# Recommendation tower: tile 2 gathered whole, eight look-ups kept for tile 3, and the look-up work moved ahead of tile 0's split

## The chip, the cores and the metric

The kernel runs on one core of a Trainium2 chip. The metric is device time in microseconds (us), the median of several executions. One further execution was profiled; all rows below are of that one. Engines are called as in the profile: PE (TensorE), DVE (VectorE), ACT (ScalarE), POOL (GpSimd) and SP (SyncE, which here only starts transfers).

## The reference

512 samples, 39 embedding tables of 16 floats a row. A gathered 512x39x16 tensor goes through two layers of pairwise products, and a small three-layer network ends it.

```python
e = jnp.stack([tbl_0[ids[:, 0]], ..., tbl_38[ids[:, 38]]], axis=1)      # 512 x 39 x 16
Xi = X0 = e; res = []
for W in (W0, W1):                     # (39*39, 128), (39*128, 128)
    z = einsum('bmd,bnd->bdmn', X0, Xi).reshape(512, 16, -1)
    Xi = einsum('bdp,po->bod', z, W)
    res.append(Xi)
h = concatenate([concatenate(res, 1).sum(-1), dense_ctx], 1)
h = maximum(h @ W_top1 + b_top1, 0); h = maximum(h @ W_top2 + b_top2, 0)
return h @ W_top3
```

19 of the tables have 1000 or 1250 rows, the others 12,500 or 125,000.

## The kernel before

The 512 samples are four tiles of 128. A tile's features (128x39x16) must lie in `feat` before its work starts; `feat` has two halves, so tile 2 takes tile 0's place and tile 3 tile 1's. The tables are ordered by size, so that positions 0 to 18 are the small ones.

There are two ways into `feat`. **Gathered:** POOL issues one indirect DMA for a table and a tile (`indirect_dma_start`, L368), in the order of tiles. **Looked up:** the small tables lie in SBUF as blocks of 125 rows. PE turns the ids of a tile (`turn_ids`, L843, four tables a job), ACT copies them out (`take_ids`, L465), DVE compares all ids with the row numbers of a block (`match`, L692), which gives a one-hot matrix, and PE multiplies that with the block (`look_up`, L858, 48 columns a table). ACT then puts the sums into `feat` (`embed`, L488 and L489). `LOOKS` says how many tables of each tile are looked up: 19, 19, 10, 10. They go in four calls: call 0 has the 8 tables of 1000 rows for tiles 0 and 1 (8 blocks), call 1 their 11 tables of 1250 rows (10 blocks), call 2 the 8 tables for tiles 2 and 3 (8 blocks), call 3 two tables of 1250 rows for tiles 2 and 3 (10 blocks, 4 of them ahead of tile 0's split and 6 behind it).

A tile's features are then split into three bf16 parts (`rest_hi` L667 and `rest_mid` L674 on DVE, `keep_top` L501 and `keep_next` L507 on ACT, in three groups of tables set by `CUTS`), and turned by PE (`turn_x`, L879), which ACT and DVE copy to `xs`. Then a loop of 112 steps begins, 28 a tile, with seven product terms to each chunk of 512 columns: DVE makes a product (`multiply`, L756), ACT rounds it (`round_z`, L555), DVE takes the remainder (`rest_z`, L766), PE multiplies with the first weights (`layer1`, L929 to L936, which counts the semaphore `l1_used` by one a step). The second layer (`g_block` L961, `layer2` L978) runs beside it. Tile 1's split stands at steps 8, 14 and 19, tile 2's at steps 37, 44 and 50.

Each engine runs its own list in written order, with waits on semaphores. On DVE it is: calls 0 and 1 of the comparisons, the sum of the first weights (L717), calls 2 and 3 up to block 3, tile 0's split, the weights' split (`split_w0`, L700 to L706), the six blocks left of call 3, the loop. On PE, `keep_warm` (L1043) puts 128x512 multiplications whose result nobody reads ahead of `turn_x` (9 of them), ahead of the loop (2), and in steps 0 to 4 (2 each). `zero_diag` (L527) is zeroing work on ACT.

POOL's list is paced. The first 8 gathers are free, the next 12 of tile 0 wait for look-ups (`FREE_FIRST`), and from gather 20 on (tile 1) gather `sent` waits for `BETWEEN * (sent - 13)` look-ups, from gather 30 on for `l1_used`, one step a gather. The first gather of tiles 2 and 3 also waits until the tile whose place it takes has been turned and copied (`lined`).

## Time and profile before

| | |
|---|---|
| median of 3 executions | 268.96 us (266.72 to 269.84) |
| profiled execution | 269.64 us, of which 267.8 us from its first to its last instruction |
| busy: PE, DVE, ACT, POOL | 228.4 us, 182.6 us, 172.4 us, 105.3 us |
| mean granted TensorE clock | 0.93 |
| gathers | 98 |

Times in the rows are from the start of the 267.8 us; the other 1.84 us of the profiled execution lie around them. A row of the timeline is: start, duration, engine, line, operation, output<-input, shape, count, and in brackets how long the engine had been idle before it and what ended that. Rows of the same kind that touch are merged. The records of PE carry modelled ends, and a few are missing.

### The profile page before, as it was taken

Reading aid. Unit: us, or ns where it says so; the run is one execution under the profiler, and the core shown is the slowest. Engines: PE = TensorE matmul, PEld = TensorE weight load, DVE = VectorE, ACT = ScalarE, POOL = GpSimd, SP = SyncE. Lnnn points to the kernel's source line nnn. Section 1 sums busy time; section 2 is a strip of 40 time slices with the busy share of each in tenths; the row PEclk is TensorE's granted clock in tenths of the full one; section 3 lists DMA queues with packets and bytes.
Section 4 is the critical chain, followed back from the end, with each engine's and each line's share of the span. In section 5 each row is a group of like instructions: output and inputs, shape, how many; then the busy total and the mean of one; then the engine's idle time right before and its main releaser. Section 6 shows DMA issues by size and latency. Waiting matters only on the chain.

```text
span 267.8 us, 4953 instructions
## 1 busy us (share of the span) xinstructions
PE 228.4 (85%) x1821; PEld 169.0 (63%) x1821; DVE 182.6 (68%) x308; ACT 172.4 (64%) x303; POOL 105.3 (39%) x102
## 2 busy tenths in 40 slices
PE   4578746958794999679979996999999999999996
PEld 4467634514462565357757765776776787777795
DVE  1448944699796198989777799877789869624001
ACT  4675761277775479587878698688876766557102
POOL 4758875506675276675756665500000000000000
PEclk9979955699798699979999997999999999999999
DMA  5900000004945022001003100000310000000000
GB/s 175 224 12 6 7 9 7 3 23 92 269 116 163 2 70 43 5 11 29 9 4 81 32 5 4 5 5 0 81 21 0 2 0 0 4 0 0 2 0 0
DMA packets 21743, 10.19 MB, mean 38 GB/s; under 512 B 11368, under 2 KB 20605, under 8 KB 21720
## 3 DMA queue, kind: packets, MB, share of 16 engines
q1 hardware_dynamic: 18584, 9.08, 13.7%
q0 software_dynamic: 3136, 0.81, 2.8%
q8 instruction: 14, 0.23, 0.4%
q14 instruction: 9, 0.07, 0.1%
HBM read 8.57 MB, written 1.31 MB: 37 GB/s over the span
## 4 chain that ended last, share of the span: by engine, by line
PE 71%; issue 10%; ACT 8%; DVE 7%; another core or an unknown queue 2%; DMA 1%; DVEq 0%; SPq 0%; ACTq 0%
PE s_bank L978 14%; PE g_bank L961 8%; PE l_bank L934 7%; PE l_bank L936 6%; PE l_bank L935 6%; PE b_bank L914 3%; PE l_bank L942 3%; PE l_bank L858 2%; PE b_bank L858 2%; PE turn_bank L901 2%; ACT z_hi L555 2%; DVE z L756 2%; PE turn_bank L879 2%; PE l_bank L929 2%
## 5 line engine op out<-in xcount | busy, mean ns | idle before, releaser
L368 POOL DMA_INDIRECT feat<-tbl,ids_sb x98 | 105.0, 1072 | 68.2 <-PE l_bank L936 29.8
L756 DVE TENSOR_TENSOR z<-factors,b_bank 128x512 f32<-128x512 f32 x88 | 60.0, 682 | 18.6 <-ACT factors L447 13.3
L555 ACT ACTIVATE z_hi<-z 128x512 fp32r<-128x512 f32 x104 | 63.6, 631 | 7.3 <-PE l_bank L936 2.8
L766 DVE TENSOR_TENSOR z_lo<-z,z_hi 128x512 fp32r<-128x512 f32 x88 | 60.2, 684 | 4.1 <-ACT z_hi L555 4.0
L978 PE MATMUL s_bank<-g,w_sb 128*128 128x128 f32 x312 | 49.6, 287 | 2.4 <-ACT g L564 2.4
L978 PEld LDWEIGHTS s_bank<-g,w_sb 128*128 128x128 f32 x312 | 44.0, 196 | 8.4 <-issue 5.0
L934 PE MATMUL l_bank<-z_hi,w_hi 128*128 128x512 f32 x88 | 46.1, 524 | 0.0
L564 ACT ACTIVATE g<-g_bank 128x640 f32<-128x640 f32 x32 | 22.5, 704 | 25.6 <-PE g_bank L961 21.3
L936 PE MATMUL l_bank<-z_hi,w_lo 128*128 128x512 f32 x88 | 35.8, 407 | 0.0
L935 PE MATMUL l_bank<-z_lo,w_hi 128*128 128x512 f32 x88 | 35.5, 403 | 0.0
L961 PE MATMUL g_bank<-diag,xit 64*128 64x160 f32 x256 | 26.7, 328 | 1.5 <-ACT g L564 1.4
L961 PEld LDWEIGHTS g_bank<-diag,xit 64*128 64x128 f32 x256 | 18.8, 190 | 12.8 <-issue 9.7
L447 ACT ACTIVATE factors<-turn_bank 128x512 f32<-128x512 f32 x30 | 17.9, 596 | 7.8 <-PE turn_bank L901 6.3
L914 PE MATMUL b_bank<-xs,sel 117*128 117x512 bf16 x48 | 19.2, 400 | 1.4 <-DVE direct_z L756 0.8
L934 PEld LDWEIGHTS l_bank<-z_hi,w_hi 128*128 128x128 f32 x88 | 17.7, 201 | 4.0 <-issue 3.2
L936 PEld LDWEIGHTS l_bank<-z_hi,w_lo 128*128 128x128 f32 x88 | 17.1, 195 | 4.0
L901 PE MATMUL turn_bank<-xs,sel 117*128 117x512 bf16 x30 | 11.8, 393 | 9.0 <-ACT factors L447 8.4
L935 PEld LDWEIGHTS l_bank<-z_lo,w_hi 128*128 128x128 f32 x88 | 17.5, 199 | 1.3 <-issue 0.5
L587 ACT ACTIVATE g<-b_bank,bt_sb 128x384 f32<-128x384 f32 (+1 forms) x8 | 3.7, 474 | 15.7 <-PE b_bank L1019 11.0
L914 PEld LDWEIGHTS b_bank<-xs,sel 117*128 117x128 bf16 x48 | 4.8, 100 | 14.0 <-issue 10.1
L436 ACT ACTIVATE xs<-turn_bank 117x1024 bf16<-117x1024 bf16 (+2 forms) x8 | 7.3, 916 | 7.2 <-PE turn_bank L879 4.8
L507 ACT ACTIVATE parts<-rest 128x352 bf16<-128x352 bf16 (+8 forms) x12 | 6.7, 558 | 8.0 <-DVE rest L667 8.0
(180 smaller groups left out, 332.9 us busy)
## 6 DMA issues: line engine op xcount, KB each, us to landing
w_sb<-w SPq DMA_DIRECT2D x3, 832.0 KB
feat<-tbl,ids_sb POOLq DMA_INDIRECT x98
lines<-line SPq DMA_DIRECT2D x4, 320.0 KB, 2.2
diag<-lines SPq DMA_DIRECT2D x32, 40.0 KB
wt_sb<-wt SPq DMA_DIRECT2D x2, 512.0 KB
g<-small SPq DMA_DIRECT2D x1, 770.0 KB
g<-small SPq DMA_DIRECT2D x1, 448.0 KB
w0p<-w_pair SPq DMA_DIRECT2D x1, 448.0 KB
```

What stands on the lines that cost most here:

```text
L368: nc.gpsimd.indirect_dma_start(feat[:, bt % 2, n * D:(n + 1) * D], None, tables[order[n]], bass.IndirectOffsetOnAxis(ids_sb[:, bt, order[n ...
L447: nc.scalar.activation(factors[:, i % F_RING, "ab".index(name), :], turn_banks[k], ACT.Copy).then_inc(turn_taken[k], 1)
L555: nc.scalar.activation(z_hi[:, s % RING, :], z[:, at, :], ACT.Copy).then_inc(rounded, 1)
L564: nc.scalar.activation(to.rearrange("p m (k q) -> p m k q", k=2), g_bank[:, :, 0:GS * HB * GW].rearrange("p k (q m) -> p m k q", m=GW), AC ...
L756: nc.vector.tensor_tensor(target, one, other, ALU.mult).then_inc(product, 1)
L766: nc.vector.tensor_sub(low[rows, s % RING, :], z[rows, SPLITS[s] % Z_RING, :], z_hi[rows, s % RING, :].bitcast(f32)).then_inc(remainder, 1)
L914: nc.tensor.matmul(b_bank[q % B_RING][:], sel[:, j, :], columns(*divmod(i, CPT)), start=True, stop=True).then_inc(selected, 1)
L934: nc.tensor.matmul(bank[:], w0_hi[:, t, :], z_hi[:, t, :], start=u == 0, stop=False)
L935: nc.tensor.matmul(bank[:], w0_hi[:, t, :], z_lo[:, t, :], start=False, stop=False)
L936: nc.tensor.matmul(bank[:], w0_lo[:, t, :], z_hi[:, t, :], start=False, stop=False).then_inc(l1_used, 1)
L961: last = nc.tensor.matmul(g_banks[h][:, q * HB * GW:(q + 1) * HB * GW], xit[rows, i % 2, r * P:(r + 1) * P], diag[rows, bt % 2, c * SUBS + ...
L978: last = nc.tensor.matmul(s2_bank[:, 0:P], w1_sb[:, order[m], :], g[:, bt % 2, m, :], start=m == 0, stop=m == F - 1)
```

## The change

`LOOKS` becomes 19, 19, 0, 8. Tile 2 is gathered in full (39 gathers). For tile 3 the 8 tables of 1000 rows are looked up, in one call (now call 2) that has tile 3 alone, so a comparison has 1024 elements a partition. Call 3 and its two tables are gone, and with them 4 of the 16 jobs of `turn_ids`. The one-hot matrices of call 2 lie in `z` and `wt2_sb`, eight of them, so that no comparison waits for a free one. All eight blocks are done ahead of tile 0's split (`LATE_FROM` = 8), the weights' split too, and nothing of the look-up follows the split. ACT rounds the weights before it embeds tile 0, and embeds tile 1 after tile 0's split. The 20 gathers of tile 1 (20 to 39) wait for nothing; those of tiles 2 and 3 (39 and 31) keep the pace of `l1_used` from gather 40 on, at 7 steps to 8 gathers. `keep_warm` ahead of the loop writes another bank and waits for tile 0's embedding only.

```diff
-LOOKS = [19, 19, 10, 10]
+LOOKS = [19, 19, 0, 8]
-MATCH_RING = [4, 4, 5, 3]
-BETWEEN, BETWEEN_FROM = 2, 13
-LATE_FROM = 4
+LATE_FROM = 8
-PACED_FROM = 30
+PACED_FROM = 40
+PACE = (7, 8)
-EMBED_AT = [8, SPT + 2]
+EMBED_AT = [10, SPT + 2]
...
-    looks = [(0, *classes[0]), (0, *classes[1]), (2, *classes[0]), (2, classes[1][0], LOOKS[2])]
-    look_class = [0, 1, 0, 1]
+    looks = [((0, 1), *classes[0]), ((0, 1), *classes[1])]
+    late = tuple(t for t in range(2, TILES) if LOOKS[t])
+    if late:
+        looks.append((late, 0, LOOKS[late[0]]))
+    look_class = [0, 1, 0][:len(looks)]
...
-                        if bt and sent < PACED_FROM:
-                            pool.wait_ge(looked_up, BETWEEN * (sent - BETWEEN_FROM))
                         if bt and sent >= PACED_FROM:
-                            pool.wait_ge(l1_used, sent - PACED_FROM + 1)
+                            pool.wait_ge(l1_used, (sent - PACED_FROM) * PACE[0] // PACE[1] + 1)
...
             act.wait_ge(zero_src, 1)
             zero_diag(0)
-            embed(0)
-            keep_top(0, 0)
-            embed(1)
             zero_diag(1)
             act.wait_ge(w0_summed, 1)
             nc.scalar.activation(w0_hi[:], w0p[:], ACT.Copy).then_inc(w0_rounded, 1)
+            embed(0)
+            keep_top(0, 0)
             keep_next(0, 0)
             for k in range(1, len(groups[0])):
                 keep_top(0, k)
                 keep_next(0, k)
+            embed(1)
...
-            for k in range(len(looks)):
-                match(k, 0, look_blocks[k] if k < 3 else LATE_FROM)
-                if k == 1:
-                    dve.wait_ge(w0_in, 32)
-                    nc.vector.tensor_add(w0p[:], w0p[:], w0m).then_inc(w0_summed, 1)
+            for k in range(2):
+                match(k, 0, look_blocks[k])
+            dve.wait_ge(w0_in, 32)
+            nc.vector.tensor_add(w0p[:], w0p[:], w0m).then_inc(w0_summed, 1)
+            if late:
+                match(2, 0, LATE_FROM)
+            split_w0()
             for k in range(len(groups[0])):
                 rest_hi(0, k)
                 rest_mid(0, k)
...
-            split_w0()
-            match(3, LATE_FROM, look_blocks[3])
+            if late:
+                match(2, LATE_FROM, look_blocks[2])
             take_x(0, CB, chunk0_taken)
...
-            look_up(2, 0, look_blocks[2])
-            look_up(3, 0, LATE_FROM)
+            if late:
+                look_up(2, 0, LATE_FROM)
             pe.wait_ge(consts_in, 32)
-            pe.wait_ge(embedded, 4)
-            keep_warm(WARM[0])
+            pe.wait_ge(embedded, embeds[0])
+            keep_warm(WARM[0], b_bank[0])
             for k in range(XJ):
                 turn_x(0, k)
-            look_up(3, LATE_FROM, look_blocks[3])
-            keep_warm(WARM[1])
+            if late:
+                look_up(2, LATE_FROM, look_blocks[2])
+            keep_warm(WARM[1], b_bank[0])
+            pe.wait_ge(embedded, embeds[1])
             fill_factor("a", 0)
```

On DVE, from the sum of the weights to tile 0's split (the names are the outputs and inputs of a comparison; `rest` and `parts` are the split, `w0_lo` and `w0_rest` the weights' split). Before:

```order
L717 TENSOR_TENSOR w0p<-w0p,xit 128x896 [waits w0_in]
L692 TENSOR_SCALAR w1_sb<-wt1_sb,numbers 125x2048 [waits looked_up,ids_taken]
L692 TENSOR_SCALAR w1_sb<-wt1_sb,numbers 125x2048 x3
L692 TENSOR_SCALAR wt2_sb<-wt1_sb,numbers 125x2048
L692 TENSOR_SCALAR w1_sb<-wt1_sb,numbers 125x2048 [waits looked_up] x3
L692 TENSOR_SCALAR w1_sb<-g,numbers 125x512 [waits looked_up,ids_taken]
L692 TENSOR_SCALAR w1_sb<-g,numbers 125x512 x2
L692 TENSOR_SCALAR w1_sb<-g,numbers 125x512 [waits looked_up]
L667 TENSOR_TENSOR rest<-feat 128x304 [waits embedded]
```

and now:

```order
L721 TENSOR_TENSOR w0p<-w0p,xit 128x896 [waits w0_in]
L697 TENSOR_SCALAR z<-wt1_sb,numbers 125x1024 [waits looked_up,ids_taken]
L697 TENSOR_SCALAR z<-wt1_sb,numbers 125x1024 x5
L697 TENSOR_SCALAR wt2_sb<-wt1_sb,numbers 125x1024 x2
L705 TENSOR_TENSOR w0_lo<-w0p,w0_hi 128x896 [waits w0_rounded]
L707 TENSOR_SCALAR w0_rest<-w0_hi,numbers 128x128
L711 SCALAR_TENSOR_TENSOR w0_rest<-w0_lo,numbers,w0_rest 128x128 [waits w0_split,w0_summed]
L672 TENSOR_TENSOR rest<-feat 128x304 [waits embedded]
```

Eight comparisons of 2048 elements became eight of 1024 with one wait at their head, the four of 512 (and, behind the split, six more) went, and the weights' split moved ahead of tile 0's split.

On PE, from call 3's last block ahead of the split to the loop's first selection (`turn_bank<-id,parts` is `turn_x`, `l_bank<-sel` is `keep_warm`). Before:

```order
L858 MATMUL g_bank<-g,w_sb 128x48 x2
L858 MATMUL s_bank<-g,w_sb 128x48 x2
L1043 MATMUL l_bank<-sel 128x512 x9
L879 MATMUL turn_bank<-id,parts 117x128 x8
L879 MATMUL g_bank<-id,parts 117x128 x8
...
L1043 MATMUL l_bank<-sel 128x512 x2
L901 MATMUL l_bank<-xs,sel 128x512
```

and now:

```order
L867 MATMUL s_bank<-g,z 128x48 x48
L867 MATMUL s_bank<-g,wt_sb 128x48 x16
L1052 MATMUL b_bank<-sel 128x512 x9
L888 MATMUL turn_bank<-id,parts 117x128 x8
L888 MATMUL g_bank<-id,parts 117x128 x8
L1052 MATMUL b_bank<-sel 128x512 x2
L910 MATMUL l_bank<-xs,sel 128x512
```

The 144 multiplications of 48 columns between call 1 and `keep_warm` became 64, and the 24 between `turn_x` and the loop are gone.

On POOL, tile 1's gathers 8 to 11. Before:

```order
L368 DMA feat<-tbl_38,ids_sb 128x16 [waits looked_up]
L368 DMA feat<-tbl_0,ids_sb 128x16 [waits looked_up]
L368 DMA feat<-tbl_6,ids_sb 128x16 [waits l1_used]
L368 DMA feat<-tbl_12,ids_sb 128x16 [waits l1_used]
L368 DMA feat<-tbl_15,ids_sb 128x16 [waits l1_used]
```

and now:

```order
L373 DMA feat<-tbl_38,ids_sb 128x16
L373 DMA feat<-tbl_0,ids_sb 128x16
L373 DMA feat<-tbl_6,ids_sb 128x16
L373 DMA feat<-tbl_12,ids_sb 128x16
L373 DMA feat<-tbl_15,ids_sb 128x16
```

None of tile 1's gathers waits any more.

## Rows read from the trace of the kernel before

**Rows 1.** The page: busy time, then forty slices with clock and DMA.

```profile
PE 228.4 (85%) x1821; PEld 169.0 (63%) x1821; DVE 182.6 (68%) x308; ACT 172.4 (64%) x303; POOL 105.3 (39%) x102
...
PEclk9979955699798699979999997999999999999999
```

**Rows 2.** Stages by windows: stretch, length, busy time (count) of each engine, clock, DMA.

```profile
20.20:31.40 11.20, 9.60 (x278) 8.81 (x276) 9.96 (x12) 6.51 (x9) 9.37 (x7) 1.00 0.06 7
31.40:34.90 3.50, 2.29 (x59) 1.93 (x59) 3.39 (x6) 3.43 (x10) 2.89 (x3) 0.92 0.06 9
34.90:41.30 6.40, 1.91 (x27) 1.36 (x25) 2.77 (x7) 2.82 (x3) 4.04 (x5) 0.50 0.06 6
41.30:45.20 3.90, 2.64 (x58) 2.38 (x57) 0.45 (x3) 0.00 (x0) 2.00 (x3) 0.50 0.04 8
54.10:62.00 7.90, 5.23 (x22) 2.33 (x22) 7.90 (x14) 6.24 (x12) 0.49 (x1) 1.00 0.11 43
```

**Rows 3.** Timeline of DVE, from call 1's fifth comparison to the loop.

```profile
24.71 2.70 DVE L692 TENSOR_SCALAR w_sb<-factors,numbers 125x2816 bf16<-125x2816 int16 x3 [0.94 <-PE l_bank L858]
...
28.40 1.83 DVE L692 TENSOR_SCALAR w_sb<-factors,numbers 125x2816 bf16<-125x2816 int16 x2
30.16 1.08 DVE L717 TENSOR_TENSOR w0p<-w0p,xit 128x896 f32<-128x896 f32 x1
31.51 2.75 DVE L692 TENSOR_SCALAR w_sb<-wt_sb,numbers 125x2048 bf16<-125x2048 int16 x4 [0.27 <-PE l_bank L858]
...
39.92 0.75 DVE L692 TENSOR_SCALAR w_sb<-wt_sb,numbers 125x2048 bf16<-125x2048 int16 x1 [3.63 <-remote]
40.59 0.87 DVE L692 TENSOR_SCALAR w_sb<-g,numbers 125x512 bf16<-125x512 int16 x3
44.91 0.35 DVE L692 TENSOR_SCALAR w_sb<-g,numbers 125x512 bf16<-125x512 int16 x1 [3.45 <-PE s_bank L858]
45.18 0.47 DVE L667 TENSOR_TENSOR rest<-feat 128x304 f32<-128x304 f32 x1
...
47.52 0.31 DVE L674 TENSOR_TENSOR parts<-rest 128x80 bf16<-128x80 f32 x1
47.75 1.09 DVE L700 TENSOR_TENSOR w_lo<-w0p,w_hi 128x896 fp32r<-128x896 f32 x1
...
49.15 0.35 DVE L706 SCALAR_TENSOR_TENSOR w_rest<-w_lo,numbers,w_rest 128x128 fp32r<-128x128 f32 x1
...
52.20 0.42 DVE L724 COPY xs<-g_bank 117x256 bf16<-117x256 bf16 x1
...
54.13 0.68 DVE L756 TENSOR_TENSOR z<-factors,b_bank 128x512 f32<-128x512 f32 x1
```

**Rows 4.** Timeline of ACT in the same stretch: embedding, zeroing, the weights' rounding.

```profile
27.07 2.43 ACT L527 ACTIVATE diag<-z 128x1280 f32<-128x1280 f32 x2
31.44 0.34 ACT L488 ACTIVATE feat<-b_bank 128x144 bf16<-128x144 f32 x1 [1.94 <-PE l_bank L858]
...
32.15 0.55 ACT L489 ACTIVATE feat<-b_bank 128x320 uint8<-128x320 f32 x1
...
34.43 2.45 ACT L527 ACTIVATE diag<-z 128x1280 f32<-128x1280 f32 x2
36.74 0.98 ACT L538 ACTIVATE w_hi<-w0p 128x896 fp32r<-128x896 f32 x1
```

**Rows 5.** The chain of waits, asked for 28 to 54 us: start, length, what.

```profile
45.66 3.84 PE l_bank L1043 x9
49.50 0.85 PE turn_bank L879 x8
50.35 0.85 PE g_bank L879 x8
...
52.62 0.43 PE l_bank L1043 x2
53.05 0.22 PE l_bank L901
```

**Rows 6.** Timeline of POOL: tile 0's last gather, then tile 1's.

```profile
30.66 1.72 POOL L368 DMA_INDIRECT feat<-tbl,ids_sb  x1 [0.30 <-PE l_bank L858]
...
34.05 1.02 POOL L368 DMA_INDIRECT feat<-tbl,ids_sb  x1 [0.30 <-issue]
35.38 1.03 POOL L368 DMA_INDIRECT feat<-tbl,ids_sb  x1 [0.30 <-issue]
```

**Rows 7.** All gathers, by line: shortest, median and longest of one, in ns.

```profile
L368 POOL DMA_INDIRECT feat<-tbl,ids_sb x98: 942/947/1888, 3.0 to 172.7; - x98
```

**Rows 8.** The page: the same gathers, busy time and mean, idle time before them.

```profile
L368 POOL DMA_INDIRECT feat<-tbl,ids_sb x98 | 105.0, 1072 | 68.2 <-PE l_bank L936 29.8
```

**Rows 9.** Timeline of DVE in the loop: the first group of tile 2's split.

```profile
109.27 0.52 DVE L667 TENSOR_TENSOR rest<-feat 128x352 f32<-128x352 f32 x1
```
**Rows 10.** Timeline of ACT at step 8: tile 2's embedding, then tile 1's split.

```profile
62.23 0.34 ACT L488 ACTIVATE feat<-g_bank 128x160 bf16<-128x160 f32 x1
62.43 0.52 ACT L489 ACTIVATE feat<-g_bank 128x320 uint8<-128x320 f32 x1
62.80 0.93 ACT L501 ACTIVATE parts<-feat 128x416 bf16<-128x416 bf16 x1
```

More of the change, by code:

```diff
@@ L136, in build @@
     ids_jobs += [(t, j) for t in range(2, TILES) for j in range(len(ids_groups[t]))]
-    ids_done = [4, 2 * len(ids_groups[0]), len(ids_jobs), len(ids_jobs)]
+    ids_done = [4, 2 * len(ids_groups[0]), len(ids_jobs)]
     groups = [list(zip([0] + cuts, cuts + [F])) for cuts in CUTS]
-    looks = [(0, *classes[0]), (0, *classes[1]), (2, *classes[0]), (2, classes[1][0], LOOKS[2])]
-    look_class = [0, 1, 0, 1]
+    looks = [((0, 1), *classes[0]), ((0, 1), *classes[1])]
+    late = tuple(t for t in range(2, TILES) if LOOKS[t])
+    if late:
+        assert all(LOOKS[t] == LOOKS[late[0]] for t in late)
+        looks.append((late, 0, LOOKS[late[0]]))
+    look_class = [0, 1, 0][:len(looks)]
+    embeds = [sum(len(banks) for banks in ((0, 0), (0, 0), *((0,) if LOOKS[q] else () for q in range(2, TILES)))[:t + 1])
+              for t in range(TILES)]
     look_blocks = [class_blocks[k] for k in look_class]
@@ L599, in _ @@
                 for t, at in zip((2, 3), EMBED_AT):
-                    if s == at:
+                    if s == at and t in late:
                         embed(t)
@@ L1055, in _ @@
             look_up(0, 2, look_blocks[0])
-            for job in range(ids_done[1], 14):
+            middle = (ids_done[1] + len(ids_jobs) + 1) // 2
+            for job in range(ids_done[1], middle):
                 turn_ids(job)
@@ L1059, in _ @@
             look_up(1, 0, 3)
-            for job in range(14, len(ids_jobs)):
+            for job in range(middle, len(ids_jobs)):
                 turn_ids(job)
@@ L1099, in _ @@
                 if s < LAG:
-                    keep_warm(WARM[2])
+                    keep_warm(WARM[2], l1_bank[0])
                 if LAG <= s < STEPS + LAG:
```

56 lines of the change are left out of this document (30 added, 26 removed).

## The prediction

> **What bounds the kernel now.** I read the page first. No engine is busy all the time, but PE is at 85%, and its clock line has its low digits in the first third [rows 1]. So I split the span at the points where the work changes [rows 2]. From 20.20 to 31.40 DVE is busy 9.96 of 11.20 us: the comparisons of call 1 set the pace. From 31.40 to 45.20, 13.8 us, only the look-ups of tiles 2 and 3 are on the way, and no engine is full: from 34.90 PE issues 27 multiplications in 6.40 us and then DVE is busy 0.45 of 3.90 us. ACT does nothing useful from 37.72 (36.74 + 0.98) on [rows 4]. Tile 0's features were complete long before: its embedding ended at 32.70 (32.15 + 0.55) [rows 4], and yet DVE's first instruction of tile 0's split stands at 45.18, behind the comparisons [rows 3]. From there the chain of waits runs through 9 multiplications of `keep_warm` (3.84 us), `turn_x` (from 49.50), more look-ups, two more of `keep_warm`, the first fill at 53.05 [rows 5], and the loop's first product at 54.13 [rows 3]. The loop is a chain of its own, of 112 steps, so whatever moves the 54.13 moves the end, if the loop finds all it needs. The work until 54.13 is serial and costs a fifth of the span; the change edits just that.
>
> **The change, part by part.** I rebuild the time until the loop along two lists, DVE's and PE's, and take the later.
>
> DVE up to the end of call 1 is the same. The gap of 0.94 us ahead of the fifth comparison of call 1 [rows 3] comes from PE, which had four more id jobs to do around that place; with them gone it may go. So the sum of the weights ends at 31.24 (30.16 + 1.08) or at 30.3; I keep both.
>
> The comparisons of the new call 2 have 1024 elements, which no row has. Four of 2048 take 2.75 us, 0.69 each, and three of 512 take 0.87 us, 0.29 each [rows 3]; 1024 lies between these, and on a line between them at 0.42. Eight are 3.4 us (bounds 2.3 and 5.5), none waits for a buffer, and they end at 33.7 to 34.6. The weights' split took 1.75 us (47.75 to 49.50) [rows 3]; now it stands on the path, and ends at 35.4 to 36.4. It waits for ACT's rounding, 0.98 us, which waits for the sum and for two pairs of `zero_diag`, 2.43 and 2.45 us from 27.07 on [rows 4]: 31.95, and rounded at 32.9, in time. Tile 0's embedding follows it on ACT, 1.26 us (31.44 to 32.70), done at 34.2, in time too. Tile 0's split took 2.65 us (45.18 to 47.83) [rows 3]; it ends at 38.1 to 39.0. Here the removed things are the 3.63 and 3.45 us that DVE stood idle among the comparisons, the four comparisons of 512 and half of each of the eight.
>
> PE has 64 multiplications after call 1 where it had 144. At call 1 the way from the last comparison (its end 30.23, 28.40 + 1.83) to ACT's embedding behind the last look-up (31.44) is 1.2 us [rows 3, 4]. So the look-ups end 1.2 us behind 33.7 to 34.6, at 34.9 to 35.8. Then 9 of `keep_warm` at the low clock, 3.84 us [rows 5], give 38.7 to 39.6. That is later than DVE's list by 0.6 us, so PE sets `turn_x`: I take 39.2, against 49.50 before. **The first term is 10.3 us.**
>
> From `turn_x` to the loop's first product it took 4.63 us (49.50 to 54.13). Now the 24 look-ups between are gone: two halves of `turn_x` at 0.85 and two of `keep_warm` at the low clock (9 took 3.84, so 0.85) are 2.55 us until the first fill, where it was 3.55 (49.50 to 53.05) [rows 5]. **The second term is 1.0 us.** What could be later: DVE's copy of `xs`, 0.42 us behind the 1.70 of `turn_x`, is not; tile 1's embedding, now behind the split on ACT (39.1 + 1.26 = 40.4) and ahead of ACT's copy of `xs`, is not, since the fill is due at 41.75. Against it, before the clock was back at full at the fill (0.22 us for it [rows 5]), and now it may still be low, two fills at twice the length: **0.4 us back.** In all 10.3 + 1.0 - 0.4 = 10.9 us, the loop begins at 43.2.
>
> In the loop I cost everything at nothing. ACT loses tile 2's embedding, 0.34 and 0.52 us at step 8 [rows 10], but from 54.10 to 62.00 DVE is the full engine (7.90 of 7.90) [rows 2]; the gain there is between nothing and 0.8. The split of tiles 2 and 3 has the same shapes. POOL issues 110 gathers where it issued 98; the cover for them is its idle time, 68.2 us in all [rows 8]. Two places can lose it. Tile 0's last gather ends at 35.07 (34.05 + 1.02) [rows 6], while DVE needs it ahead of the last 0.56 us of the split, at 37.5 to 38.5: 2.4 us for the data to land, and that is the tightest margin. The other is tile 2, below.
>
> The sum against the profiled execution: 269.64 - 10.9 = 258.7 us. The median shown is 0.68 us below that execution, so 258.1 us.
>
> **The rivals.** *A slow spell of PE comes along.* The 27 multiplications in 6.40 us, at a clock of 0.50, are not explained by their size: right behind them 58 take 3.90 us at the same clock [rows 2]. If the spell belongs to its time or to the place in PE's list behind it, it falls on `keep_warm` and `turn_x`, 25 instructions which take 5.5 us anyway, and costs little. If it begins earlier, inside the 64 look-ups, it costs what it costs now beyond their own pace, up to 5 us; and a late last gather of tile 0 has a price of the same kind. I take 3.5 us: 261.6, range 260.5 to 264. Chance 0.17.
>
> *More is gained.* If PE's clock, which fell from 1.00 to 0.50 behind call 1 [rows 2], doesn't fall or is back sooner, since fewer comparisons hold PE up, 9 of `keep_warm` take 2.0 us and DVE's list decides: 38.1, and the fills are at full clock: 1.1 + 0.4 + 0.4 us and the 0.8 of step 8 give up to 2.7 us more, 255.4 to 257. Chance 0.15.
>
> *The gathers hold up the loop: slower than before.* Tile 2 now needs 22 gathers for the first group of its split, not 12, and POOL gets to them only behind tile 1's 20. That is 42 gathers, one after another from 35.38 [rows 6]. They are due at tile 2's first split, 109.27 before [rows 9], 98.4 with the loop 10.9 us earlier. At the mean of all gathers, 1.07 us [rows 8] and 0.30 between two, they end at 92.9, 5.5 us ahead. It decides from (98.4 - 35.4) / 42 = 1.50 us a gather on; to lose the whole gain and 1% more, 13.6 us, each must take 1.82 us. Gathers of 1.72 us stand beside comparisons [rows 6] and the longest is 1.89 [rows 7], so the price exists, but the median is 0.95 [rows 7], and with 1.25 us a gather they end at 87.9. Slower than before by over 1%, near 272: chance 0.03; a loss of part of the gain by this way, 261 to 266, another 0.04.
>
> That neighbourhood has a rule in the Trainium skill, "SBUF — State Buffer", section "Who interferes with whom": a VectorE `tensor_scalar` in a two-port mode and GpSimd shut each other out of a port pair for the whole instruction, while `tensor_tensor` has no such mode. By that rule the gathers beside the comparisons are the slow ones and those beside the loop's products the fast ones, which the trace bears out (1.72 us at 30.66 between comparisons, a median of 0.95); it would put the end of the 42 gathers at 87.9.
>
> *The change does not do what it says.* If the loop, not its start, were the bound, by w1's or tile 1's arrival at an absolute time, the loop would stretch by what the start gives. Nothing in it waits for absolute time: SP's transfers wait for `lined` and `l1_used`, which move along. Within 1% of before: 0.04.
>
> **How the numbers follow.** A measurement here can tell about 1%, 2.7 us, from no change. The forecast's own case, 257 to 260.5, has 0.57; more gained 0.15; the spell 0.17; the gathers in part 0.04; same 0.04; slower 0.03. Faster by over 1% is 0.93. The range runs from 255 (the DVE end of both lists with 0.8 from step 8) to 264.5 (the spell at 5 us beyond the forecast, with the 0.94 us of call 1 not given back). Since all terms are of one stage of one execution, I don't make it narrower.
>
> **What the profile after should show.** The eight comparisons of 1024 elements near 0.42 us a piece, starting near 31, with no idle time among them; the first row of tile 0's split near 36, not 45; `turn_x` near 39; the first product near 43; POOL without a pause from 15 us to about 60, tile 2's twenty-second gather by 93; and from the first product to the end 213.6 us, as before (267.8 - 54.1). If the last number has grown, the gathers or the clock took it. If the first product stands at 46 or later, it was the spell or tile 0's last gather.

## The result, and the profile after

The changed kernel takes 281.39 us (median of 10 runs, 277.31 to 284.89) against 269.36 us (10 runs) for the kernel before. The ratio is 1.038, 95% interval 1.033 to 1.044: **slower by 3.8%**, where 258.1 us and a gain were forecast. The profiled execution took 288.14 us, its span is 286.3 us. It is one of the longer ones, so its totals are some us above the typical, and I lean on a stage only where the experiments repeat it.

I read the stages first, with the cuts at the first product (42.42) and at three later products. Windows of the changed kernel; columns as in [rows 2]:

```profile
20.20:31.40 11.20, 8.93 (x270) 8.06 (x270) 11.07 (x16) 7.55 (x8) 9.37 (x7) 1.00 0.05 7
31.40:34.90 3.50, 3.38 (x55) 2.14 (x56) 3.39 (x9) 2.23 (x6) 3.19 (x2) 1.00 0.06 9
34.90:41.30 6.40, 3.56 (x24) 2.07 (x23) 3.10 (x8) 3.75 (x10) 4.88 (x6) 0.81 0.06 6
42.42:46.30 3.88, 2.72 (x11) 0.91 (x11) 3.88 (x8) 2.61 (x5) 2.96 (x4) 1.00 0.07 8
46.30:59.70 13.40, 4.19 (x16) 2.48 (x16) 4.43 (x9) 4.54 (x9) 10.28 (x11) 0.86 0.61 145
59.70:72.20 12.50, 4.52 (x9) 2.13 (x9) 5.83 (x9) 3.41 (x5) 8.19 (x8) 0.50 0.20 48
```

The start is as forecast. The loop is not. The window of 13.40 us is steps 4 to 7 and the next one, 12.50 us, steps 8 to 11. In them PE, DVE and ACT are all idle most of the time; the one engine that works is POOL, with 11 gathers in 13.40 us. DVE's timeline of the changed kernel shows both halves: the comparisons, the weights' split and tile 0's split without a hole (beside [rows 3]), then the loop with two holes.

```profile
29.05 1.08 DVE L721 TENSOR_TENSOR w0p<-w0p,xit 128x896 f32<-128x896 f32 x1
30.05 2.46 DVE L697 TENSOR_SCALAR z<-wt_sb,numbers 125x1024 bf16<-125x1024 int16 x6
32.42 0.87 DVE L697 TENSOR_SCALAR wt_sb<-wt_sb,numbers 125x1024 bf16<-125x1024 int16 x2
33.22 1.08 DVE L705 TENSOR_TENSOR w_lo<-w0p,w_hi 128x896 fp32r<-128x896 f32 x1
...
37.73 0.24 DVE L672 TENSOR_TENSOR rest<-feat 128x80 f32<-128x80 f32 x1 [0.65 <-DMA feat<-tbl,ids_sb]
...
42.42 0.68 DVE L763 TENSOR_TENSOR z<-factors,b_bank 128x512 f32<-128x512 f32 x1
...
51.84 0.69 DVE L773 TENSOR_TENSOR z_lo<-z,z_hi 128x512 fp32r<-128x512 f32 x1
59.66 0.69 DVE L763 TENSOR_TENSOR direct_z<-factors,b_bank 128x512 f32<-128x512 f32 x1 [7.14 <-remote]
...
71.01 0.69 DVE L763 TENSOR_TENSOR direct_z<-factors,b_bank 128x512 f32<-128x512 f32 x1 [6.40 <-remote]
```

What do the two late products wait for? By the code for `l1_used`, PE's count of finished steps of layer 1. The profile can't name a releaser ("remote"), because the matmul that should have released them ended long before by its record. The trace's events of that semaphore fit: it is counted up at 56.82 and 59.64, ACT goes on at 56.91 and DVE at 59.66, while the last matmuls that count it are recorded as ended at 51.30 and 51.98. So PE's results arrive late, and not the gathered data: the only wait of DVE's split for a gather is the 0.65 us at 37.73. The list of waits of the changed kernel (engine, line, waited for: total, times, longest) has these waits of DVE, and ACT's for the same count:

```profile
DVE direct_z L763 <- remote: 17.6, 3, 7.1
ACT z_hi L560 <- remote: 16.7, 2, 9.9
```

POOL in the same stretch runs without a pause until 66.5, one gather every 1.25 us; the timeline of POOL in the changed kernel:

```profile
54.94 0.94 POOL L373 DMA_INDIRECT feat<-tbl,ids_sb  x1 [0.30 <-issue]
56.19 0.95 POOL L373 DMA_INDIRECT feat<-tbl,ids_sb  x1 [0.30 <-issue]
...
65.57 0.95 POOL L373 DMA_INDIRECT feat<-tbl,ids_sb  x1 [0.30 <-issue]
68.37 0.95 POOL L373 DMA_INDIRECT feat<-tbl,ids_sb  x1 [1.85 <-remote]
```

From the first product to the end it is 243.9 us (286.3 - 42.4) where before had 213.6. So 11.7 us were gained and some 30 lost in this execution, about 24 in the median one. The change lets three suspects loose. Theory 1: POOL's ten last gathers of tile 1, which no longer wait for the loop's steps (`PACED_FROM` 30 to 40). Theory 2: the transfers of the diagonals and of w1 (DMA share 0.61 in the window of 13.40 us), which now start earlier. Theory 3: twelve gathers more in the loop.

### The profile page after: what moved, and what is told of

Same layout as the page of the kernel before. It is cut to its first block, busy times and chain, and to the rows that moved or that the text cites. A ratio compares the mean times of both kernels' runs of the same rounds, so it can differ in the third digit from the quotient of the medians.

```text
span 286.3 us, 4691 instructions
## 1 busy us (share of the span) xinstructions
PE 228.6 (80%) x1693; PEld 167.6 (59%) x1693; DVE 178.5 (62%) x298; ACT 170.3 (59%) x297; POOL 118.3 (41%) x114
## 4 chain that ended last, share of the span: by engine, by line
PE 60%; ACT 13%; another core or an unknown queue 11%; issue 9%; DVE 4%; DMA 1%; POOL 1%; ACTq 0%; DVEq 0%; SPq 0%
PE s_bank L987 13%; PE g_bank L970 7%; PE l_bank L943 6%; PE l_bank L945 6%; PE l_bank L944 6%; ACT z_hi L560 4%; PE l_bank L951 3%; PE b_bank L923 2%; PE l_bank L938 2%; PE l_bank L867 2%; PE turn_bank L910 2%; PE turn_bank L888 2%; ACT factors L452 2%; PE l_bank L941 1%
## 5 line engine op out<-in xcount | busy, mean ns | idle before, releaser
L373 POOL DMA_INDIRECT feat<-tbl,ids_sb x110 | 118.1, 1073 | 59.9 <-issue 24.2
L987 PEld LDWEIGHTS s_bank<-g,w_sb 128*128 128x128 f32 x312 | 44.3, 197 | 10.1 <-issue 6.8
L943 PE MATMUL l_bank<-z_hi,w_hi 128*128 128x512 f32 x88 | 47.7, 542 | 0.0
L945 PE MATMUL l_bank<-z_hi,w_lo 128*128 128x512 f32 x88 | 36.9, 419 | 0.0
L944 PE MATMUL l_bank<-z_lo,w_hi 128*128 128x512 f32 x88 | 36.5, 415 | 0.0
L923 PE MATMUL b_bank<-xs,sel 117*128 117x512 bf16 x48 | 19.9, 415 | 9.6 <-DVE direct_z L763 8.4
L943 PEld LDWEIGHTS l_bank<-z_hi,w_hi 128*128 128x128 f32 x88 | 18.4, 209 | 4.5 <-issue 3.2
L763 DVE TENSOR_TENSOR direct_z<-factors,b_bank 128x512 f32<-128x512 f32 x8 | 5.5, 685 | 24.8 <-remote 17.6
L945 PEld LDWEIGHTS l_bank<-z_hi,w_lo 128*128 128x128 f32 x88 | 17.7, 202 | 4.2
L944 PEld LDWEIGHTS l_bank<-z_lo,w_hi 128*128 128x128 f32 x88 | 18.3, 208 | 1.4 <-issue 0.5
L888 PE MATMUL turn_bank<-id,parts 128*117 128x128 bf16 x56 | 5.4, 251 | 13.5 <-ACT parts L512 6.7
L583 ACT ACTIVATE xit<-l_bank 128x512 f32<-128x512 f32 x16 | 9.6, 597 | 8.2 <-remote 6.3
```

The lines of the kernel that those rows point to most:

```text
L373: nc.gpsimd.indirect_dma_start(feat[:, bt % 2, n * D:(n + 1) * D], None, tables[order[n]], bass.IndirectOffsetOnAxis(ids_sb[:, bt, order[n ...
L763: nc.vector.tensor_tensor(target, one, other, ALU.mult).then_inc(product, 1)
L923: nc.tensor.matmul(b_bank[q % B_RING][:], sel[:, j, :], columns(*divmod(i, CPT)), start=True, stop=True).then_inc(selected, 1)
L943: nc.tensor.matmul(bank[:], w0_hi[:, t, :], z_hi[:, t, :], start=u == 0, stop=False)
L944: nc.tensor.matmul(bank[:], w0_hi[:, t, :], z_lo[:, t, :], start=False, stop=False)
L945: nc.tensor.matmul(bank[:], w0_lo[:, t, :], z_hi[:, t, :], start=False, stop=False).then_inc(l1_used, 1)
```

## The experiments

Ratios are to the kernel before, run beside each variant on the same chip, where its median was 264.4 to 266.0 us. Lengths of stages are of one profiled execution each. Names that begin with a_ are variants of the changed kernel, those with b_ of the kernel before.

### First: which of the three

**a_hold10** gives back one thing, the wait of tile 1's last ten gathers:

```diff
-PACED_FROM = 40
+PACED_FROM = 30
```

> The changed kernel, with the last ten gathers of tile 1 held back again, one for each step of the loop, as they were before the change (all later ones move along by ten). Theory 1 (the twenty gathers of tile 1 in one unbroken row, which now runs on to 66.5 us, beside the loop's first steps, the diagonals and w1, hold up PE, so that steps 3 to 8 take 18 us): that stall goes, and the time is 257 to 264 us. Theory 2 (the transfers of the diagonals and of w1 start 11 us earlier and fill the queues by themselves): no more than 5 us is gained, 276 to 282 us. Theory 3 (12 gathers more in the loop are too many for it): 276 to 282 us as well, with the stalls spread over the loop.

264.17 us, ratio 0.998 (0.991 to 1.005). That is 4.0% less than the changed kernel's 1.038, some 10.8 us, and the stretch of steps 4 to 7 is 4.9 us instead of 13.4. Theory 1 holds for the largest piece, though just outside its range; but the gain of the start is still missing, so it isn't all.

**b_free10** does the reverse to the kernel before:

```diff
-                        if bt and sent >= PACED_FROM:
+                        if bt > 1:
                             pool.wait_ge(l1_used, sent - PACED_FROM + 1)
```

> The kernel before the change, with one edit: the last ten gathers of tile 1 don't wait for the loop's steps, so that they run in one row as far as they go. Theory 1 (the unbroken row into the loop's first steps is what costs): slower than before by 5 to 15 us, with PE idle between 50 and 70 us. Theories 2 and 3 (transfers of w1, or the number of gathers in the loop): within 1% of before, since neither is touched.

269.16 us, ratio 1.015 (1.007 to 1.023): slower, but by 3.9 us, less than expected. Here only eight gathers were left when the loop began at 52.9, and steps 4 to 7 took 7.2 us, not 4.2. That suggests that the length of the row matters, not only that there is one.

**a_w1_late**:

```diff
-                if i < W1_PIECES:
-                    if i == 0:
+                if 1 <= i <= W1_PIECES:
+                    if i == 1:
                         sp.wait_ge(looked_up, first_match[-1])
-                    m = slice(i * F // W1_PIECES, (i + 1) * F // W1_PIECES)
+                    m = slice((i - 1) * F // W1_PIECES, i * F // W1_PIECES)
```

> The changed kernel, with each of the three pieces of w1 asked for one chunk (7 steps) later. Theory 2 (w1 and the diagonals together, at 49 to 75 us, hold up the loop): most of the stall at 50 to 70 us goes, 262 to 270 us. Theory 1 (the row of gathers does it alone): within 1% of the changed kernel, 278 to 283 us, and the three pieces of w1 then take about 7 us each, as before the change, where one took 20 us.

277.85 us, ratio 1.047 (1.037 to 1.056): no better than the changed kernel. Its profile is plainer than the time. The first stall stands between the products of steps 7 and 8 (53.8 and 60.2 us), and w1's first piece is asked for only as it ends:

```profile
60.11 24.03 SPq L424 DMA_DIRECT2D w_sb<-w  x3
```

So w1 is not needed for the stall, and theory 2 falls as far as w1 goes; the diagonals were not moved. The first product came at 46.4 here, with the changed kernel's instructions ahead of it, where that had 42.42: starts differ by some us from one execution to the next.

**a_less10**:

```diff
-                    for n in range(max(lo, LOOKS[bt]), hi):
+                    for n in range(max(lo, 10 if bt == 2 else LOOKS[bt]), hi):
...
```

> The changed kernel without the first ten gathers of tile 2 (columns 0 to 9 of tile 2 are then not its own features, so this part of the result is left out); tile 2 has 29 gathers as before the change, and later gathers wait for earlier steps by ten. Theory 3 (too many gathers in the loop): 4 to 12 us less than the changed kernel. Theories 1 and 2: the stall at 50 to 70 us stays, and the time is within 1% of the changed kernel or 1 to 3 us less.

276.14 us, ratio 1.030 (1.019 to 1.041): at most a few us better, and steps 4 to 7 took 18.8 us here, with 13 gathers in them. The stall at the loop's begin is not a matter of tile 2's number of gathers. (Ten columns of tile 2 are left out of the result here, as are the missing features in every variant below that leaves gathers out.)

### Second: what the gathers cost in all

**a_none23** and **b_none23** issue none of the gathers of tiles 2 and 3:

```diff
-            for bt in range(TILES):
+            for bt in range(2):
...
-                if hi > LOOKS[bt]:
+                if bt < 2 and hi > LOOKS[bt]:
```

> The kernel of a_hold10 without any gather of tiles 2 and 3 (their gathered features are left out; the work on them is the same). Theory 3 (each gather that POOL issues beside the loop costs the loop time, and the change has 12 more of them there): steps 8 to 68 take, as in b_none23, 10 us or more less than the 100.0 us of the kernel before, and the two kernels' loops are then equal within 2 us, so that this kernel is ahead of b_none23 by the 10 to 12 us of its start. Theory 4 (something else in the loop is slower after the change, such as the clock or the order of instructions): its steps 8 to 68 stay behind those of b_none23 by some 8 us.

> The kernel before the change without any gather of tiles 2 and 3 (their gathered features are left out), as the base line for a_none23. Theory 3: faster than the kernel before by 0.3 to 0.8 us for each of the 58 gathers, 15 to 45 us at most. Theory 4: gathers cost the loop nothing, within 1% of before.

a_none23: 247.21 us, ratio 0.930 (0.922 to 0.939). b_none23: 257.29 us, ratio 0.969 (0.959 to 0.978). They differ by 10.1 us, which is the gain of the start, **whole**. From the first product to the end they take 206.0 and 207.0 us (profiled executions). So the loop itself is untouched by the change; what differs are POOL's gathers beside it. In before 58 gathers of tiles 2 and 3 cost the loop 6.6 us (213.6 - 207.0), in a_hold10 70 of them cost 17.7 (223.7 - 206.0). That is no price for a gather: twelve more cost 11 us. Theory 4 falls, and of theory 3 it is left open what the price depends on. These sizes come from one execution each; by the ratios the gathers cost some 8 us in before (1.000 less 0.969) and 18 in a_hold10 (0.998 less 0.930), 10 us more.

**b_more12** puts twelve gathers more into the kernel before, behind the first twelve of tile 2:

```diff
                         sent += 1
+                        if bt == 2 and n < 22:
+                            nc.gpsimd.indirect_dma_start(
+                                extra[:, (n - 10) * D:(n - 9) * D], None, tables[order[n - 10]],
+                                bass.IndirectOffsetOnAxis(ids_sb[:, bt, order[n - 10]:order[n - 10] + 1], 0)
+                            ).then_inc(extra_in, 16)
```

> The kernel before the change, with twelve gathers more for tile 2, each right behind one of its first twelve and into memory that nobody reads. Theory 3: the time grows by what a gather costs the loop, 0.4 to 0.8 us each, 5 to 10 us, 270 to 276. Theory 4: within 1% of before.

280.34 us, ratio 1.055 (1.043 to 1.066), 14.4 us for twelve gathers, more than expected. Nobody waits for them, and DVE's splits wait for no gather in its profile. The loss sits at steps 24 to 35.

**a_look88** takes eight gathers out again: `LOOKS = [19, 19, 8, 8]` in a_hold10.

> The kernel of a_hold10 with 8 tables of tile 2 looked up as well, so that call 2 compares 2048 elements again, and 8 gathers fewer are in the loop (102 in all, 98 before, 110 after). Theory 3: the loop gains 5 us or more on a_hold10 and the start loses 2 to 4: 260 us, first product near 45. Theory 4: slower than a_hold10 by 2 to 4 us, 267 us.

278.0 us, ratio 1.052 (1.043 to 1.061): against both theories as written. Its loop is shorter, 218.0 us for 223.7, but its first product comes at 57.0, not at 45. Windows of a_look88, PE alone (stretch, length, busy (count), clock, DMA), show where:

```profile
36.00:40.00 4.00, 2.29 (x46) 0.82 0.09 10
40.00:44.00 4.00, 1.60 (x23) 0.50 0.07 6
44.00:48.00 4.00, 1.36 (x18) 0.50 0.08 6
48.00:52.00 4.00, 3.16 (x44) 0.50 0.02 2
```

PE does 18 to 23 multiplications in 4 us while POOL gathers in a row, and 44 in the next 4 us, at the same clock of 0.50: POOL's row ended at 47.6. The timeline of PE in a_look88 shows that it goes on in small groups, with idle time between them for which the profile names no releaser ("issue"):

```profile
43.10 0.32 PE L867 MATMUL g_bank<-g,z 125*128 125x48 bf16 x4 [1.06 <-issue]
43.83 0.24 PE L867 MATMUL g_bank<-g,z 125*128 125x48 bf16 x2 [0.41 <-issue]
```

This looks like the slow spell of [rows 2] (27 in 6.40 us), which the prediction left unexplained.

### Third: is it the gather, its number or its density

**b_pool12**: in each of b_more12's twelve places three memsets of 128x384 on POOL in place of the gather.

```diff
+                        if bt == 2 and n < 22:
+                            for j in range(3):
+                                if n > 10 or j:
+                                    pool.wait_ge(extra_in, 3 * (n - 10) + j)
+                                nc.gpsimd.memset(extra[:], 0.0).then_inc(extra_in, 1)
```

> The kernel before the change, with POOL kept busy in place of the twelve more gathers of b_more12: at each of the twelve places three memsets of 128x384 elements in a buffer that nobody reads, some 1.3 us. If POOL at work is what holds up the others (its access to SBUF, or the other gathers coming later), the time grows as in b_more12, by 10 us or more. If it is the gather itself, within 1% of before, up to 3 us slower.

275.36 us, ratio 1.032 (1.025 to 1.039), so neither answer as written. The time alone misleads; the stages tell it. Beside the memsets POOL is as full as before, but the gathers start 2.5 us apart (timeline of POOL in b_pool12):

```profile
87.40 0.95 POOL L370 DMA_INDIRECT feat<-tbl,ids_sb  x1 [0.15 <-issue]
88.36 1.39 POOL L379 MEMSET extra<- 128x384 f32 x3
89.90 0.95 POOL L370 DMA_INDIRECT feat<-tbl,ids_sb  x1 [0.16 <-issue]
```

and steps 24 to 27 take 6.1 us with PE and its clock full, exactly as in b_none23, which has no gather there. The windows of these four steps, one kernel each (columns as in [rows 2]): b_pool12,

```profile
85.00:91.10 6.10, 6.10 (x39) 3.82 (x37) 3.61 (x7) 4.55 (x8) 5.55 (x10) 1.00 0.12 19
```

b_none23,

```profile
84.70:90.80 6.10, 6.10 (x39) 3.82 (x37) 3.62 (x7) 4.54 (x8) 0.00 (x0) 1.00 0.10 21
```

the kernel before,

```profile
85.20:95.60 10.40, 9.15 (x40) 5.79 (x41) 3.66 (x7) 5.57 (x9) 4.03 (x5) 0.67 0.03 3
```

and b_more12:

```profile
84.30:100.40 16.10, 9.03 (x43) 5.93 (x44) 3.78 (x7) 5.60 (x10) 10.20 (x12) 0.68 0.06 6
```

Same work, 39 to 43 multiplications: 6.1 us with gathers 2.5 us apart or none, 10.4 behind a row of six gathers that start 1.2 to 1.5 us apart (76.5 to 83.0 us), 16.1 where such a row goes on to 89.8 us. What b_pool12 loses comes at two later places. The 3.8 us at steps 36 to 39 are late data: the memsets have put tile 2's gathers back, and its first split waits for them. DVE has no releaser here, but ACT's part of the same split names it (timelines of DVE and of ACT in b_pool12):

```profile
107.71 0.58 DVE L674 TENSOR_TENSOR rest<-feat 128x352 f32<-128x352 f32 x1 [3.69 <-issue]
107.70 0.81 ACT L508 ACTIVATE parts<-feat 128x352 bf16<-128x352 bf16 x1 [3.62 <-DMA feat<-tbl,ids_sb]
```

The 7.1 us at steps 44 to 47 have 1.2 us of late data in them, and one wait of 6.30 us whose releaser is "remote" again and which ends at 129.18. That one stands in the row with which POOL makes up for its delay, from 107.7 us on. POOL being at work costs nothing beyond the delay of its own gathers; a row of gathers does cost, but not from its first gather on: twelve of this row had started before the wait began.

**b_plain12**: an ordinary transfer of 128 rows of 64 bytes from POOL's queue in each of the twelve places.

```diff
-                            nc.gpsimd.indirect_dma_start(
...
+                            nc.gpsimd.dma_start(extra[:, (n - 10) * D:(n - 9) * D],
+                                                tables[order[30]][0:P, :]).then_inc(extra_in, 16)
```

> The kernel before the change, with twelve ordinary transfers from POOL's queue in place of the twelve more gathers of b_more12, each of the same 128 rows of 64 bytes, but from addresses that are known and not looked up row by row. If the small packets or the queue are what costs, 10 us or more slower than before, as b_more12. If it is the row-by-row part of an indirect transfer, within 1% of before.

269.16 us, ratio 1.010 (1.006 to 1.014), 2.6 us instead of 14.4, and again no loss in steps 24 to 39, but 5.6 us at steps 48 to 51, where nine gathers catch up (and a wait for late data, 2.3 us, at steps 44 to 47). It is not just packets of that size from that queue; but since the ordinary transfers also keep the gathers 1.8 us and more apart, it isn't a clean test of the indirect part.

**b_late12**: the twelve gathers behind all others, each with a wait for one more step.

```diff
+            for n in range(12):
+                pool.wait_ge(l1_used, 70 + n)
+                nc.gpsimd.indirect_dma_start(
+                    extra[:, n * D:(n + 1) * D], None, tables[order[n]],
+                    bass.IndirectOffsetOnAxis(ids_sb[:, 2, order[n]:order[n] + 1], 0)
+                ).then_inc(extra_in, 16)
```

> The kernel before the change, with the twelve more gathers of b_more12, but behind all others and one for each step of the loop, steps 70 to 81, where POOL is idle. If the number of gathers is what costs, 10 us or more slower than before, as b_more12. If it is their density (gathers without a pause between them), within 1% of before: at most 0.2 us each.

266.47 us, ratio 0.994 (0.981 to 1.007). The same twelve gathers that cost 14.4 us in a row cost nothing that can be measured when they start 1.4 to 2.8 us apart. Place and density change together here, but b_pool12 changed the density alone in the old place. **It is the density**, with two limits. Up to step 70 this kernel has the instructions of the kernel before, and yet steps 24 to 27 lost 1.1 us in its profile where before lost 4.2, with five gathers in each: the price of a given row differs by some 3 us between executions. And six gathers 1.25 us apart in steps 8 to 11 of b_none23 cost nothing (5.8 us, for 5.7 in b_only0 without them); there DVE is the full engine, and PE has 2.3 us of idle time in 5.80.

**b_only0** looks at the time ahead of the loop: only tile 0's gathers are left (`for bt in range(1)`, and one memset for tile 1's columns).

> The kernel before the change, with the twenty gathers of tile 0 alone (those of tiles 1 to 3 are left out, and tile 1's columns are set to zero by one memset). If gathers in a row also hold up PE ahead of the loop, where 27 multiplications took 6.40 us at 34.9 to 41.3, that stretch shrinks to 2 to 3 us and the first product comes at 47 to 50 us, not at 54; the loop takes 206 us as without the gathers of tiles 2 and 3. If the slow stretch has another cause, the first product stays at 53 to 54 us.

251.41 us median, with the first product at 46.4, even a little sooner than expected, and a loop of 201.0 us, where 206 was expected. The window of the slow spell in b_only0, beside the third row of [rows 2]:

```profile
34.90:41.30 6.40, 5.92 (x93) 4.38 (x94) 5.46 (x14) 4.82 (x8) 0.04 (x1) 0.59 0.04 4
```

93 multiplications for 27, with POOL nearly silent.

### Fourth: can a pause save it

Each of these puts one memset behind a gather, or three in the last. I had counted on 1.67 us between two gathers with one memset (1.25 + 0.42); the timelines show 1.55, and 2.5 with three.

```diff
                         sent += 1
+                        if sent > 30:
+                            for _ in range(1):
+                                if spaces:
+                                    pool.wait_ge(spaced, spaces)
+                                nc.gpsimd.memset(spacer[:], 0.0).then_inc(spaced, 1)
+                                spaces += 1
```

**b_space**, in the kernel before:

> The kernel before the change, with one memset of 128x384 elements (0.42 us) on POOL behind each gather from the thirty-first on, so that two gathers start no less than 1.67 us apart in the loop, where 1.25 was the least. If short rows of gathers are what the loop of before loses by (213.6 us where it is 207.0 without gathers), the loop takes 208 to 211 us and the kernel is 1 to 2% faster. If only long rows cost, it stays within 1%. If 1.67 us apart is no better than 1.25, it is the same or a little slower.

266.73 us, ratio 1.010 (1.003 to 1.018). From step 4 to 47 its loop is within 1 us of the loop without gathers at every stage of four steps (steps 24 to 27 lose nothing), then it waits for late data, 9.4 us in three waits. So the pause cures the one loss and brings another.

**a_space**, in a_hold10:

> The kernel of a_hold10 with such a memset behind each gather from the thirty-first on. With 80 gathers due in the loop, tile 2's twenty-second is due some 50 us after the first product and is the thirty-second of them, which at 1.67 us apart is 53 us. If a pause of this length is enough, the loop loses 3 to 6 us by late gathers in place of 17.7: 252 to 257 us. If not, within 1% of a_hold10 (264 us).

275.26 us, ratio 1.040 (1.030 to 1.051). Steps 8 to 35 lose nothing, and then this, in DVE's timeline of a_space:

```profile
92.30 0.69 DVE L781 TENSOR_TENSOR z_lo<-z,z_hi 128x512 fp32r<-128x512 f32 x1
103.06 0.52 DVE L680 TENSOR_TENSOR rest<-feat 128x352 f32<-128x352 f32 x1 [10.07 <-DMA feat<-tbl,ids_sb]
```

Tile 2's twenty-second gather was issued by 101.5. All waits of its splits for gathers together are 25.7 us, as much as the loop takes beyond that of a_none23 (230.6 for 206.0): with this pause nothing but late data is left.

**a_space88**, in a_look88, with `PACED_FROM = 26`:

> The kernel of a_look88 (8 tables of tile 2 looked up too, 102 gathers) with the memset behind each gather from the twenty-seventh on, and with fourteen gathers of tile 1, not ten, held back for the loop's steps. If the row of gathers ahead of the loop held up the look-ups of call 2 (23 multiplications in 4 us, 44 once POOL paused), the first product comes at 46 to 50 us, not at 57, the loop takes 209 to 213 us, and the kernel is the fastest so far, 255 to 262 us. If not, the first product stays near 57: 268 to 275 us.

279.49 us, ratio 1.059 (1.050 to 1.067); first product at 51.5, 5.5 us sooner than in a_look88, and 19.7 us of waits for late gathers.

**b_gap1**, three memsets behind each of tile 1's first ten gathers in the kernel before:

> The kernel before the change, with three memsets (1.39 us) behind each of the first ten gathers of tile 1, which start at about 30 us and run beside the look-ups of calls 2 and 3, so that they start 2.5 us apart. If the row of gathers is what slows PE there (27 multiplications in 6.40 us), the stretch shrinks and the first product comes at 47 to 51 us, with 2 to 6 us off the time. If not, the first product stays at 53 to 54 us and the time within 1%.

267.31 us, ratio 1.011 (1.002 to 1.020), first product at 53.9: the stretch changed, the start did not. The window 34.90 to 41.30 has 116 multiplications, not 27, but the spell stands earlier, at 20.20 to 31.40, 148 where [rows 2] has 278. Up to 30 us b_gap1 doesn't differ from the kernel before in a single instruction, and b_space and b_late12, alike there too, have 153 and 151. So the spell ahead of the loop moves from execution to execution, and these spaced gathers came too late for it. What makes it is not shown: beside an early spell only tile 0's gathers have run, but b_only0, which has them all, has none in its profile (278 and 93 multiplications in the two windows), and its four times spread over 5.5 us.

### Last: the row alone

**a_free_none** is a_none23 with `PACED_FROM = 40`, nothing else.

> The kernel of a_none23 (no gathers of tiles 2 and 3, their features left out), with the last ten gathers of tile 1 not held back, as in the changed kernel: 15 gathers then follow one another from the first product on. If the row delays PE's results, the loop's steps 0 to 12 take 4 to 12 us longer than the 14.1 us of a_none23, with no wait for gathered data, and the time is 251 to 259 us. If a row as short as this does nothing and only the transfers of later tiles did, within 1% of a_none23 (247 us).

258.19 us, ratio 0.975 (0.963 to 0.986), 11.0 us more than a_none23. Steps 4 to 7 in a_free_none,

```profile
45.80:59.80 14.00, 4.19 (x16) 2.48 (x16) 4.36 (x9) 4.54 (x9) 10.65 (x12) 0.81 0.66 152
```

and in a_none23:

```profile
46.10:50.50 4.40, 2.91 (x12) 1.75 (x13) 4.36 (x8) 3.13 (x7) 2.17 (x3) 1.00 0.29 84
```

14.0 for 4.4 us, with DVE busy 4.36 in both, no gather of a later tile, and no late data (one wait of 0.7 us in the whole span). Nor is it the loading of code: the profile's transfers named "instruction" are one in each of the two stretches, 0.65 us at 50.1 in a_free_none and 0.58 us at 50.4 in a_none23. DVE's timeline in a_free_none has the hole in one piece, and it ends where the last gather but one of the row does (58.86 + 0.94):

```profile
59.80 0.69 DVE L763 TENSOR_TENSOR direct_z<-factors,b_bank 128x512 f32<-128x512 f32 x1 [9.64 <-issue]
```

**a_cut** is a_hold10 with smaller first pieces of tile 2 and fewer gathers for each step:

```diff
-CUTS = [[19, 34], [26, 33], [22, 31], [22, 31]]
+CUTS = [[19, 34], [26, 33], [14, 26], [22, 31]]
-PACE = (7, 8)
+PACE = (9, 10)
```

> The kernel of a_hold10 with tile 2's features split in pieces of 14, 12 and 13, not 22, 9 and 8, and the gathers of the loop at nine for ten steps, not seven for eight, so that they stand slightly closer to one for each step. If pacing alone decides, less than the 17.7 us that a_hold10 loses in its loop: 258 to 263 us, the first that is faster than before. If the number that is due by step 50 decides, 53 gathers in some 70 us, it stays within 1% of a_hold10, 262 to 266 us.

272.01 us, ratio 1.030 (1.019 to 1.041): worse than a_hold10, with 4.1 us of waits for data as well. No version here that does the whole work beats the kernel before.

The losses by stage, from DVE's timelines: the length of four steps in us, beyond that of a_none23 (4.4, 6.2, 6.2, 6.0), with the gathers that POOL issued in them. The 3.8 of b_pool12 at steps 36 to 39 is late data, the other large entries are late results.

| kernel | steps 4-7 | 24-27 | 36-39 | 44-47 | first product to end |
|---|---|---|---|---|---|
| before | -0.2 (1) | +4.2 (5) | +0.6 (4) | -0.4 (3) | 213.6 |
| changed | +9.0 (10) | +4.3 (5) | +0.1 (4) | -0.4 (3) | 243.9 |
| a_hold10 | +0.5 (2) | +3.8 (5) | 0.0 (4) | -0.7 (3) | 223.7 |
| b_more12 | -0.2 (1) | +9.9 (11) | 0.0 (4) | -0.7 (3) | 224.5 |
| b_pool12 | -0.2 (1) | 0.0 (2) | +3.8 (5) | +7.1 (9) | 220.4 |
| a_less10 | +14.3 (13) | +4.3 (5) | +0.7 (5) | -0.3 (4) | 233.9 |
| a_free_none | +9.6 (11) | 0.0 (0) | 0.0 (0) | -0.7 (0) | 212.6 |

## Why the prediction was wrong

**The first term** (`turn_x` at 39.2, 10.3 us gained) was right: the eight comparisons take 0.42 us each, tile 0's split begins at 34.88, `turn_x` at 38.5. The tightest margin, tile 0's last gather, was indeed used up, by 0.65 us. **The second term** (1.0 us, less 0.4 for the clock) was right too, a little on the safe side: the first product came at 42.42, for 43.2 forecast. a_none23 against b_none23 shows that these 10 us reach the end, so the view that the loop is a chain that whatever moves its first product moves was right as well.

**The step that failed is "in the loop I cost everything at nothing"**, and in it the sentence that the cover for POOL's twelve more gathers is its idle time, 68.2 us in all [rows 8]. I asked whether POOL has time for them. The runs show that it is the others who pay: in a long row of gathers 1.25 us apart PE's results come late (11.0 us for the row's 15 gathers in the loop of a_free_none, 14.4 us for twelve more in b_more12), while those 2.5 us apart cost nothing. The forecast's "POOL without a pause from 15 us to about 60" was in the text, as a sign that all goes well; it was the fault. It makes two terms, both put at nothing:

- the row of tile 1's gathers, which runs into the loop: 11.0 us (a_free_none less a_none23), 10.8 us by the other way (changed kernel less a_hold10);
- the denser gathers of tiles 2 and 3: 17.7 us where they cost 6.6, so 11.1 us (some 10 by the ratios).

With the 11.7 us gained that is 269.4 - 11.7 + 11.0 + 11.1 = 279.8 us, for 281.4 measured. The rest of 1.6 us is within what such parts differ by between executions; that the sum comes so close is in part luck.

**The rivals.** *The gathers hold up the loop* had the right actor and the right sign, with a chance of 0.03. It was priced as data that come late at tile 2's first split, and decided from 1.50 us a gather. (Its 1.50 and 1.82 us are from start to start, with the 0.30 us between two gathers; the 1.72 and 1.89 us beside them are without it, so the price was nearer than it was made.) That didn't happen in the changed kernel: its splits in the loop waited for no gather, and a gather took 1.07 us on average, as before. The price came in another coin, much earlier, ahead of step 8. It did happen as the forecast describes in a_space, where a pause made the gathers late: 10.07 us at that very split. *A slow spell of PE* was right in that the spell is a thing of its own, but I let it end ahead of the loop. [Rows 2] had a clue: 27 multiplications in 6.40 us, with five gathers beside them, and right behind them 58 in 3.90 with three, at the same clock, so the clock isn't it. I wrote that they "are not explained by their size" and went on. *The change does not do what it says* was wrong: the pair a_none23 and b_none23 shows that the loop gives back nothing of the start by itself.

The rule of the Trainium skill that I weighed (SBUF — State Buffer, "Who interferes with whom") was about what slows a gather; the gathers of the loop are indeed the short ones, 0.95 us. Of the others it says that PE and ACT never wait on anyone, in a section on SBUF's ports. Here ACT waited up to 9.9 us for PE's results beside a row of gathers, by whatever path, and the measurement decides. And b_pool12 shows that POOL's own work in SBUF, 36 memsets beside `tensor_tensor`, delays nobody.

**Why pacing alone can't have both.** From step 0 to 49 the changed kernel has 54 gathers to issue (110, less 31 of tile 3 and the 25 issued before the first product), and without losses that is about 70 us (in a_none23 66.3 up to step 48 and 73.3 up to step 52): 1.3 us each, a row without a pause. The kernel before has 39 in the same 70 us, 1.8 us each. The twelve gathers and the shorter start press in the same direction; a_space and a_cut show both ends of the choice, late data or late results.

## What to carry to other kernels

Before an engine's idle time is taken as free, ask what its work does to its neighbours: add a dozen of the same instructions to the old kernel, once in a row and once spread, and read the stages. A start that gets shorter takes time away from everything that ran under it, and that work has to go somewhere; divide it by the time that is left up to each due point. And a stretch in the old trace in which all engines are idle but one is a term that needs an owner before the sum is closed.

## What I had not expected of the hardware

- Gathers of 128 rows by an indirect transfer, 1.25 us apart, a dozen in a row, go with late matmul results: 11 to 13 of them made four steps of the loop 9.9 to 14.3 us longer (b_more12, a_less10). The recorded matmuls end in time; who waits for them goes on up to 10 us later. With 2.5 us between two starts the effect is nil, at 1.55 us it is under 1 us for four steps (b_space). A row doesn't cost from its first gather on, and the same row cost 1.1 us in one execution and 4.2 in another.
- It isn't POOL's occupancy (memsets: nil over steps 16 to 35). Whether it is the indirect part of the transfer, the rate of its packets, or the row of POOL's instructions is open, and so is the path by which it reaches PE; instructions of that kind by another engine weren't tried.
- The granted clock of PE falls to 0.50 in such stretches (59.70 to 72.20 in the changed kernel), but isn't what slows it: a_look88's counts of 18 and 44 in 4 us stand at the same clock.
- Executions of the same instructions have the spell ahead of the loop at different times (27 multiplications at 34.9 to 41.3 in one, 153 for 278 at 20.2 to 31.4 in another), with the loop's begin at 52 to 54 us in all of them.
